# Batches 0 and 1 reordered, and a second output tile of batch 0 in plain fp32

### What is the reference?

```python
w = weight[adapter_ids]
x = x + einsum('bij,bkj->bik', x, w)                  # stage 1
base = einsum('btd,od->bto', x, W)                    # stage 2
logits = einsum('btd,ed->bte', x, Wr) + language_bias # +5 for the batch's language
gates = top-2 of logits, softmax over the two
h = einsum('btd,erd->bter', x, A)
x = x + base + 2.0 * einsum('bter,bte,eor->bto', h, gates, B)
```

### What does the change do?

Nine things differ:

- In batch 0 the half rows 2 and 3 (output tile 1) are no longer split; their tile is multiplied in plain fp32 like tile 0.
- All 16 half rows of batch 0 are asked for ahead of the residual weights, whose first three were interleaved with rows 10 to 15.
- ScalarE issues two of its four x loads, then makes a one-column copy into `e2` (an activation), then issues the other two.
- ScalarE and VectorE split x of batch 0 whole, and then the rows from 4 on.
- VectorE in batch 0 puts one row's split between a tile's sum and that tile's split, and makes T3's sums by themselves, the first in stage 1.
- TensorE in stage 2 of batch 0 makes the plain fp32 products with B12 first, one token half after the other, then those with B11; the first step of A22 times B21 goes ahead of the last step of A12.
- VectorE splits the weights B of the experts behind the first gates, and batch 1's first rows later.
- ScalarE rounds T3 at the end of batch 0, T1 in the first half of batch 1's stage 1, and T2 ahead of y in the second half.
- In batch 1's stage 2 VectorE makes the first gates ahead of T4's splits; ScalarE reads the logits' top two ahead of both `u2` snapshots.

The diff, cut to its core:

```diff
-ASIS = 2
+ASIS = 4
...
-            for m in range(1, 10):
+            for m in range(1, 2 * OT):
                 load_a(0, a_id, m)
             sp.dma_start(lang_sb[:], lang_ids).then_inc(lang_in, 16)
-            for m in range(10, 2 * OT, 2):
-                load_w((m - 10) // 2)
-                load_a(0, a_id, m)
-                load_a(0, a_id, m + 1)
-            for k in range(3, K):
+            for k in range(K):
...
+            for i in range(XP // 2):
+                load_first_x(act, i)
+
+
+            act.wait_ge(zeros_set, 1)
+            nc.scalar.copy(e2[:], out_sb[:, 0, 0:1]).then_inc(table_in, 1)
+            for i in range(XP // 2, XP):
+                load_first_x(act, i)
+            act.wait_ge(table_in, 1)
             for i in range(XP):
-                ks = slice(i * K // XP, (i + 1) * K // XP)
-                act.dma_start(x_raw[:, ks, :], xT[0, :, ks, :]).then_inc(x_in[i], 16)
-            high_x(0, 0)
-            high_x(0, 1)
-            high_a(0, ASIS)
-            high_x(0, 2)
-            high_x(0, 3)
-            for m in range(ASIS + 1, RING + 2):
+                high_x(0, i)
+            for m in range(ASIS, RING + 3):
...
+                    if b == PLAIN and o >= KC:
+                        high_t(T2, o - KC)
                     high_y(b, o)
                     if RING <= m < 2 * OT:
                         high_a(b, m + 1)
                     if b == PLAIN:
-                        high_t(T3 if o < KC else T2, o % KC)
-                        if o >= KC:
-                            high_t(T4, o - KC)
+                        high_t(T1 if o < KC else T4, o % KC)
...
+                for k in range(KC):
+                    high_t(T3, k)
...
                     if b == 0:
-                        for m in (2 * o + RING + 2, 2 * o + RING + 3):
-                            if m < 2 * OT:
-                                low_a(b, m)
+                        m = 2 * o + RING + 2
+                        if m < 2 * OT:
+                            low_a(b, m)
+                        sum_y(b, o)
+                        if m < 2 * OT:
+                            low_a(b, m + 1)
+                        if KC - 1 <= o < 2 * KC - 1:
+                            sum_t1(o - KC + 1)
+                        elif o == OT - 1:
+                            sum_t3(0)
+                        low_y(b, o)
+                        if o == 2:
+                            language_bias()
+                        if KC - 1 <= o < 2 * KC - 1:
+                            low_w(o - KC + 1)
+                        continue
                     sum_y(b, o)
-                    if b > 0:
-                        for m in (2 * o + 4, 2 * o + 5):
-                            if RING <= m < 2 * OT:
-                                low_a(b, m)
+                    for m in (2 * o + 4, 2 * o + 5):
+                        if RING <= m < 2 * OT:
+                            low_a(b, m)
+                    if b == PLAIN and o > KC:
+                        low_t(T2, o - KC)
                     low_y(b, o)
-                    if b == 0 and o == 2:
-                        language_bias()
-                    if b == 0 and o >= KC - 1 and o < 2 * KC - 1:
-                        sum_t1(o - KC + 1)
-                        low_w(o - KC + 1)
-                    if b == PLAIN:
+                    if b == PLAIN and o <= KC:
                         low_t(T3 if o < KC else T2, o % KC)
...
             def stage2_first():
                 low_w(KC)
                 low_a21(0)
                 for k in range(1, KC):
+                    sum_t3(k)
                     sums_t(k)
                     low_w(k + KC)
-                low_b()
                 for i in range(XP - 1):
                     low_x(1, i)
                 gates(0, 0)
-                low_a(1, 0)
-                low_a(1, 1)
+                low_b()
                 low_hgT(0, 0)
                 gates(0, 1)
+                low_a(1, 0)
+                low_hgT(0, 1)
+                low_a(1, 1)
                 low_x(1, XP - 1)
-                low_a(1, 2)
-                low_hgT(0, 1)
-                for m in range(3, RING):
+                for m in range(2, RING):
                     low_a(1, m)
...
                     low_s(b, s)
-                if b == PLAIN:
-                    for k in range(KC):
-                        low_t(T4, k)
                 gates(b, 0)
                 if b == PLAIN:
-                    for k in range(KC):
-                        low_t(T1, k)
+                    for op in (T4, T1):
+                        for k in range(KC):
+                            low_t(op, k)
...
-                        if b == 0 and o == 0:
-                            if k < KC and k % 2 == 0:
+                        if b == 0 and m < ASIS:
+                            if m == 0 and k % 2 == 0:
                                 pe.wait_ge(first_in[k // 2], 16)
-                            elif k == KC:
-                                pe.wait_ge(a_in[1], 16)
-                            if k % (K // XP) == 0:
+                            elif m > 0 and k % KC == 0:
+                                pe.wait_ge(a_in[m], 16)
+                            if o == 0 and k % (K // XP) == 0:
                                 pe.wait_ge(x_in[k // (K // XP)], 16)
...
-                pe.wait_ge(y_sum, OT - 2)
-                for k in range(KC):
-                    pe.wait_ge(y_split, k + 1)
-                    pe.wait_ge(w_split, splits(k))
-                    plain(k, y_hl[:, A11], (CC,), (0,), k == 0, False)
-                    for t, bank in ((0, CX), (1, CD)):
+                for t, bank in ((0, CX), (1, CD)):
+                    if t == 1:
+                        pe.wait_ge(y_sum, OT - 2)
+                    for k in range(KC):
+                        if t == 0:
+                            pe.wait_ge(y_sum, k + 1)
+                            pe.wait_ge(w_diag, diagonals(k))
                         for run in range(2):
                             last = nc.tensor.matmul(ps[:, bank + run, 0:Q], x_raw[:, k, t * P:(t + 1) * P],
                                                     w_raw[B12][:, k, 1, run * Q:(run + 1) * Q],
                                                     start=(k == 0), stop=False)
                 last.then_inc(b12_used, 1)
+                for k in range(KC):
+                    pe.wait_ge(y_split, k + 1)
+                    pe.wait_ge(w_split, splits(k))
+                    plain(k, y_hl[:, A11], (CC,), (0,), k == 0, False)
                 pe.wait_ge(a21_split, 1)
                 pe.wait_ge(y_sum, OT)
                 for k in range(KC):
                     last = plain(k, s_hl[:, A21], (CB,), (0,), k == 0, False)
                 last.then_inc(a21_used, 1)
                 for k in range(KC, K):
+                    if k == K - 1:
+                        plain(KC, y_hl[:, A22], (CB,), (0,), False, False)
                     pe.wait_ge(y_split, k + 1)
                     pe.wait_ge(w_split, splits(k))
                     last = plain(k, y_hl[:, A12], (CC, CX), (0, 1), False, k == K - 1)
                 last.then_inc(h_done, 1)
-                for k in range(KC, K):
+                for k in range(KC + 1, K):
                     last = plain(k, y_hl[:, A22], (CB,), (0,), False, k == K - 1)
                 last.then_inc(h_done, 1)
                 for k in range(KC, K):
```

More of the change, by code:

```diff
@@ L132, in build @@
         zeros_set = sem("zeros_set")
+        table_in = sem("table_in")
         consts = sem("consts")
@@ L238, in half_of, with load_first_x @@
             return 1 - h if op == T4 else h
+        def load_first_x(engine, i):
+            ks = slice(i * K // XP, (i + 1) * K // XP)
+            engine.dma_start(x_raw[:, ks, :], xT[0, :, ks, :]).then_inc(x_in[i], 16)
         S_AT = {S1: (1, 1), S2: (0, 0), S3: (0, 1), S4: (1, 0)}
@@ L441, in stage1 @@
                     if b == 0:
-                        for m in (2 * o + RING + 2, 2 * o + RING + 3):
+                        for m in (2 * o + RING + 3, 2 * o + RING + 4):
                             if m < 2 * OT:
@@ L485, in stage2 @@
                 if b == PLAIN:
-                    for k in range(KC):
-                        high_t(T1, k)
+                    weight_of_second(b, 0)
                 snapshot(b, "u2", 0)
-                weight_of_second(b, 0)
+                if b > PLAIN:
+                    weight_of_second(b, 0)
                 snapshot(b, "u2", 1)
@@ L551, in sum_y @@
                     dve.wait_ge(x_split, XP)
+                    dve.wait_ge(half_done, ASIS)
                 y = x_raw[:, o, :]
@@ L586, in sum_t1, with sum_t3, sums_t @@
                                         ALU.subtract).then_inc(t_sum[T1 - T1], 1)
-            def sums_t(k):
+            def sum_t3(k):
                 dve.wait_ge(half_done, 2 * OT)
                 dve.wait_ge(w_diag, diagonals(k + KC))
```

(33 more changed lines are left out.)

### What did one profiled run look like?

How to read it: one execution, slowest core, us unless ns; L and a number is a source line. 1 busy time by engine, 2 the same in 40 slices (tenths; PEclk the granted TensorE clock), 3 DMA queues, 4 the chain that set the end, 5 groups by cost and what they waited for, 6 DMA issues and landing times.

```text
span 410.7 us, 7377 instructions
## 1 busy us (share of the span) xinstructions
PE 399.6 (97%) x2718; PEld 374.5 (91%) x2718; DVE 290.2 (71%) x733; ACT 176.4 (43%) x377; POOL 6.4 (2%) x17
## 2 busy tenths in 40 slices
PE   7999989999899999999999999999999999999996
PEld 3998889999898999889998899989999899988996
DVE  1877985789947786587765877577865787658733
ACT  3746614577414364244523436153541545334320
POOL 0130000000000000000000000000000000000000
PEclk9999999999999999999999999999999999999999
DMA  7994302853028530573307622195304842064002
GB/s 233 392 386 172 104 2 81 261 173 103 2 69 266 178 105 2 151 242 120 104 0 242 216 89 73 42 276 195 105 0 136 248 131 102 3 219 140 0 2 102
DMA packets 31715, 56.08 MB, mean 137 GB/s; under 512 B 3648, under 2 KB 8128, under 8 KB 31680
## 3 DMA queue, kind: packets, MB, share of 16 engines
q1 hardware_dynamic: 31104, 54.58, 41.0%
q10 hardware_dynamic: 576, 1.05, 0.8%
HBM read 47.22 MB, written 8.39 MB: 135 GB/s over the span
## 4 chain that ended last, share of the span: by engine, by line
PE 76%; DVE 11%; SPq 4%; issue 3%; DMA 3%; ACT 2%; DVEq 0%; ACTq 0%
PE ps L894 34%; PE ps L820 22%; PE ps L822 11%; PE ps L852 6%; DVE w_hl L536 4%; PE ps L832 2%; DMA early_raw<-w_adapt 2%; SPq L272 2%; DMA a_raw<-w_adapt 1%; DVE w_raw L585 1%; DVE x_raw L554 1%; DVE s_hl L536 1%; DVE a_hl L536 1%; PE ps L817 1%; ACT a_hl L375 1%
## 5 line engine op out<-in xcount | busy, mean ns | idle before, releaser
L820 PE MATMUL ps<-x_hl,a_hl 128*128 128x512 f32 x384 | 134.0, 395 | 0.0
L822 PE MATMUL ps<-x_hl,a_hl 128*128 128x256 f32 x464 | 129.3, 279 | 0.0
L536 DVE TENSOR_TENSOR a_hl<-a_raw,a_hl 128x512 fp32r<-128x512 f32 x116 | 77.7, 687 | 27.2 <-ACT a_hl L375 27.2
L894 PE MATMUL ps<-w_hl,s_hl 128*128 128x290 f32 x672 | 94.1, 298 | 1.9 <-ACT out_sb L421 1.9
L894 PEld LDWEIGHTS ps<-w_hl,s_hl 128*128 128x128 f32 x672 | 91.2, 189 | 2.7 <-issue 2.0
L822 PEld LDWEIGHTS ps<-x_hl,a_hl 128*128 128x128 f32 x464 | 87.5, 189 | 0.0
L820 PEld LDWEIGHTS ps<-x_hl,a_hl 128*128 128x128 f32 x384 | 72.0, 188 | 16.9 <-issue 0.2
L375 ACT CAST a_hl<-a_raw 128x512 fp32r<-128x512 f32 x116 | 68.5, 618 | 17.3 <-DMA a_raw<-w_adapt 16.8
L894 PE MATMUL ps<-w_hl,y_hl 128*128 128x290 f32 x504 | 70.5, 298 | 0.0
L894 PEld LDWEIGHTS ps<-w_hl,y_hl 128*128 128x128 f32 x504 | 68.2, 189 | 0.3
L421 ACT COPY out_sb<-ps 128x290 f32<-128x290 f32 x56 | 22.3, 401 | 42.9 <-PE ps L894 42.9
(11 more groups left out here) (73 smaller groups left out, 371.7 us busy)
## 6 DMA issues: line engine op xcount, KB each, us to landing
a_raw<-w_adapt SPq DMA_DIRECT2D x117, 256.0 KB, 3.4
x_raw<-xT SPq DMA_DIRECT2D x28, 256.0 KB, 4.1
out<-out_sb SPq DMA_DIRECT2D x16, 384.0 KB, 4.0
early_raw<-w_adapt SPq DMA_DIRECT2D x10, 256.0 KB, 5.9
w_raw<-w_res SPq DMA_DIRECT2D x8, 290.0 KB, 6.2
out<-out_sb SPq DMA_DIRECT2D x16, 128.0 KB, 3.6
w_raw<-w_res SPq DMA_DIRECT2D x8, 162.0 KB, 6.0
x_raw<-xT ACTq DMA_DIRECT2D x4, 256.0 KB, 4.1
```

The costliest lines, as they stand in the source:

```text
L536: return nc.vector.tensor_tensor(to, raw, high.bitcast(F32), ALU.subtract)
L820: nc.tensor.matmul(bank, a_h, x_hl[:, k, :, :].rearrange("p h n -> p (h n)"), start=(k == 0), stop=False)
L822: last = nc.tensor.matmul(bank[:, 0:TOK], a_l, x_hl[:, k, 0, :], start=False, stop=(k == K - 1))
L894: last = nc.tensor.matmul(ps[:, bank + run, 0:Q], y[:, yl, k, :], w_hl[op][:, k, half_of(op, h), run * Q:(run + 1) * Q], start=(start and ...
```

### How fast was the old version?

| | us |
|---|---|
| time, median of 3 | 413.42 |
| profiled execution, its own time | 412.44 |
| its span | 410.7 |
| TensorE (PE) busy | 399.6 (97%) |
| VectorE (DVE) busy | 290.2 (71%) |
| ScalarE (ACT) busy | 176.4 (43%) |
| granted TensorE clock, mean | 1.00 |
| DMA, mean over the span | 137 GB/s |

### What did the forecast say?

TensorE, busy 97% of the span, was taken as the bound, with time to gain only where it stands still. +0.85 - 2.7 - 1.0 - 0.4 = -3.25 us, shaved to -3.0 us, gave 410.4 us, range 408.7 to 412.0.

### Did it help?

Run time went down by 1.1%.

| | before | after |
|---|---|---|
| time, median of 4, us | 413.18 (412.29 to 413.94) | 408.24 (407.77 to 409.02) |
| ratio to before, 95% interval | | 0.9894 (0.987 to 0.9917) |
| span of the profiled execution, us | 410.7 | 406.6 |

The kernel became faster, by 3.4 to 5.4 us (0.9917 and 0.987 of 413.18). Measured once more, beside two experiments, the ratio was 0.9916 (0.9886 to 0.9946).

The account below looks back on a forecast made before the run.

Parts of the forecast that it names:

- The gap of 2.05 us before the last weight and the shorter one before it should close: Batch 0: VectorE, with adapter rows asked for first, finishes residual-weight splits earlier, ending TensorE's waits; 2.6 to 3 us gained.
- About 0.85 us more on TensorE: Batch 0, second output tile: plain fp32 takes 3.72 us where 24 matmuls of high and low parts would take 2.88 us.
- I count 1 us of the 1.52 as regained: Before the first real matmul: the last two x loads follow the table load, so the first adapter row queues less; 1 us.
- In batch 1 ... I count only 0.4 us: Batch 1: of TensorE's 1.9 us wait for ScalarE's snapshots, 0.4 us gained, VectorE having the same work in another order.
- The strongest way to a slower time: x's second half stalls the first tile about 1 us, VectorE's batch 1 chain takes the gain back; with fp32 cost, 414.5 us.
- The sum, -3.0 us for 410.4: Whole kernel: terms sum to -3.25 us, shaved to -3.0 us since VectorE is nearly full through batch 0.

### Why the kernel became faster, and what the prediction had right

**The main cause.** Before, VectorE fell behind TensorE in batch 0 and TensorE had to wait 2.57 us for the last splits of the residual weights. After, VectorE's last split ends at 48.28 us and not at 53.79, TensorE comes to it at about 52.0 us, and the wait is 0. Batch 1 begins 2.97 us earlier (62.95 against 65.92 us). VectorE's new order of batch 0 put alone into the old kernel (with ScalarE rounding one adapter row further ahead, as that order needs) cut the wait to 0.16 us and gave 0.9934, 2.7 of the 3.5 to 4.4 us that the whole change measured at.

**How the order does that.** With that order alone VectorE does the same operations, but from output tile 3 on it no longer stands idle between two of them. In the kernel before, a tile's sum, its rounding on ScalarE and its split stood one behind the other:

```profile
27.82 0.42 DVE L554 TENSOR_TENSOR x_raw<-ps,x_raw 128x256 f32<-128x256 f32 x1
28.71 0.58 DVE L536 TENSOR_TENSOR y_hl<-x_raw,y_hl 128x256 fp32r<-128x256 f32 x1 [0.47 <-ACT y_hl L383]
29.21 0.89 DVE L585 TENSOR_TENSOR w_raw<-w_raw,w_raw 128x580 f32<-128x580 f32 x1
```

VectorE waits 0.47 us for ScalarE with the next weight sum ready behind the split. In the kernel after the weight sum stands between them:

```profile
24.07 0.41 DVE L563 TENSOR_TENSOR x_raw<-ps,x_raw 128x256 f32<-128x256 f32 x1
24.40 0.75 DVE L594 TENSOR_TENSOR w_raw<-w_raw,w_raw 128x580 f32<-128x580 f32 x1
25.07 0.41 DVE L543 TENSOR_TENSOR y_hl<-x_raw,y_hl 128x256 fp32r<-128x256 f32 x1
```

From tile 3 on these idles added up to 0.37 + 4 x 0.47 = 2.25 us, and four times some 0.1 us between a weight sum and the split that needs it made 0.4 us more, 2.65 us in all. From the start of tile 3's sum to the end of the last split VectorE took 28.51 us before and 25.86 us with the order alone: 2.65 us less. (The last split came 2.73 us earlier.) The Trainium skill, "TensorE: Matmul & The Clock Gate", section "Architectural detail: the array is 16× 32×32, not 1× 128×128", says that ScalarE and VectorE take their queues strictly in order. The trace agrees: the ready sum waited 0.47 us behind the split.

**The parts stand in for each other.** The fp32 tile alone gave 0.9967, and the last split came 1.49 us earlier, in a profile in which an adapter row also landed sooner; asking for the rows earlier, alone, brought 0.8 us and no measurable gain; TensorE's order alone, 0.9991, gave none that could be measured. With VectorE's old order put back in stage 1 of the changed kernel the last split still came in time (50.57 us for 51.9) and TensorE did not wait. The wait is gone as soon as enough of the parts are there, so their gains do not add. In the changed kernel VectorE starts tile 3's sum at 20.96 us and not at 25.28, and then it is VectorE that waits for TensorE: 0.32, 0.47 and 0.50 us ahead of the last three tiles' sums. How the start's new order (x's loads, the table load, x's splits) bears on this was not tested by itself.

**Point by point.**

- "The gap of 2.05 us before the last weight and the shorter one before it should close: about 2.6 to 3 us gained" was right in place and size, and in the cause so far as VectorE's chain of splits had to end sooner. From the first matmul of tile 3 to batch 1 TensorE took 48.61 us before (17.31 to 65.92) and 45.28 after (17.67 to 62.95): 3.33 us. But the reason given first, that the adapter rows are asked for earlier, was the lesser one: alone it moved the chain 0.8 us. VectorE's own order moved it 2.73 us, and the idle times that it fills were not named.
- "About 0.85 us more on TensorE" for the fp32 tile was too high: measured 0.35 us (9.88 against 9.53 us from the first real matmul to tile 3). The 3.72 us that were taken as the first tile's price held the end of its last matmul; by starts, the 16 fp32 records took 11.15 - 7.78 = 3.37 us.
- "I count 1 us of the 1.52 as regained" at the start was wrong; nothing was regained. The step that failed is that the last two x loads would go out behind the table load. In the kernel after:

```profile
0.74 0.86 ACTq L244 DMA_DIRECT2D x_raw<-xT  x2
...
1.63 1.28 ACT L524 ACT_TABLE_LOAD   x1 [1.63 <-PEq L1007]
1.70 0.87 ACTq L244 DMA_DIRECT2D x_raw<-xT  x2
...
7.57 0.62 ACT L369 CAST x_hl<-x_raw 128x512 fp32r<-128x512 f32 x1 [1.01 <-DMA x_raw<-xT]
...
7.79 5.45 PE L822 MATMUL ps<-x_raw,a_raw 128*128 128x256 f32 x24 [0.81 <-DMA a_raw<-w_adapt]
```

  All four loads had gone out by 2.57 us, as before (0.74 + 1.82 = 2.56 us), since ScalarE's queue issued them while the table was loading, and the first real matmul began at 7.79 us in place of 7.78. Over all profiles it began at 7.57 to 8.25 us with the new start and at 7.35 to 8.23 us with the old one. The table load itself came 0.97 us earlier, but nothing had waited for it: before, it ended at 3.88 us, and ScalarE then stood another 0.31 us until x had landed.
- "In batch 1 ... I count only 0.4 us" was a little low: batch 1 took 0.67 us less (51.16 against 51.83 us). With its old order in the changed kernel it took 52.65 us: VectorE, which met the earlier start with the old list, would have given back 0.4 to 0.8 us of batch 0's gain (52.21 us in a second profile); the new order turned that into a gain. Batch 1's new order alone, put into the old kernel, gave 0.9979. By the medians of whole executions this share is not settled (3.1 us by one comparison, 0.2 us by another); by the executions with a mean clock of 0.998 or more on one chip it is about 0.9 us (409.06 against 408.16 us).
- The strongest way to a slower time was that x's second half lands late and stalls the first tile by about 1 us, while batch 1 gives the gain back: 414.5 us, though a stall of 1 us and a price of 0.85 us on 413.42 make 415.3 us. x's last part had landed by 7.57 us, ahead of the first row, and TensorE ran both fp32 tiles without a gap. The part on batch 1 was sound: with the old list there, some of the gain would have gone.
- The sum, -3.0 us for 410.4, fell short of the 3.5 to 4.4 us measured. The median of 408.24 us lies 0.5 us under the low end given, 408.7; the ratio on 413.42 us gives 409.0. In the profiles, +0.35, -3.33 and -0.67 us make -3.65 us at the start of batch 2 (114.11 against 117.75 us: 3.64); the remaining 0.5 us of the spans' difference (4.1 us) come behind it, where the change alters nothing, and that stretch differs by up to 1.0 us between the profiles of all versions (292.1 to 293.2 us). Against those -3.65 us the forecast counted 1 us too much at the start, and too little elsewhere: the tile was 0.5 us too dear, the waits 0.6 us and batch 1 0.3 us too small, and 0.25 us was shaved off. That such errors largely cancel is luck.
- What the prediction left out: a wait of this length can cost more than itself. In two profiles of other versions (the old kernel with batch 1's order alone, the changed one with VectorE's old order in stage 1) a wait of TensorE of 1.8 us was followed by about 3 us at a granted clock of 0.50 to 0.51, and about 1.5 us were lost. The old kernel has two waits of 1.5 to 1.84 us behind the start, the changed one a single one of 1.8 us. The timed executions show the effect: 27 of 63 of the old kernel had a mean granted clock of 0.993 to 0.996 and were 1.1 to 1.4 us longer in the median than the others of their set, while of the changed kernel 1 of 11 had. It is not the main part: the executions at 0.998 or more still differ by 3.5 us on one chip (411.70 against 408.16 us).

### What carries over to other kernels?

When a busy engine waits at the end of a helper engine's long list, look for the small idles in the helper's list, here 0.4 to 0.5 us at each hand-over to a third engine, and put ready work between the two ends of the hand-over; no operation has to go. Ask when the busy engine comes to the last result: once the helper is earlier than that, further relief is worth nothing, and parts that each help alone do not add up. And give the next stage's list the same look, since it is met earlier.

### What did the runs show of the hardware?

In two profiles a wait of TensorE of 1.8 us, one in batch 0 and one in batch 1, was followed by about 3 us at half clock (granted 0.51 and 0.50, the level of 1.2 GHz), while waits of the same length at the same places in other profiles were not (1.84 us in batch 0 of the kernel before, 1.8 us in batch 1 of the kernel after). In batch 0, 42 matmuls took 7.42 us so in place of 5.90. Over all timed executions a mean clock of 0.993 to 0.996 stood in 40 of 85 for the three versions whose longest wait for a weight in batch 0 was 1.8 us (the old kernel, with the loads' order alone, with batch 1's order alone), and in none of 27 for the three where it was 0.16 to 1.02 us (TensorE's order, VectorE's order or the fp32 tile alone).

ScalarE's DMA issues ran beside its table load: 1.70 to 2.57 us, within the load's 1.63 to 2.91. The Trainium skill, "ScalarE: Activation LUTs", section "What ACT_TABLE_LOAD costs", gives about 1283 ns for the load, and the trace has 1.28 us.
